# A four-layer attention and expert kernel: output projection inside the attention's stage, shared expert beside routing, weights quantised beside expert blocks, filler products on TensorE

## The diff under test

- Filler products (`stay_busy`: bfloat16 products into a PSUM bank that nothing reads) stand in TensorE's stream ahead of waits: in `normalise`, routing, at the start of the expert blocks, in nearest context, and at the end of the combine of `e0`.
- The output projection is in the attention's own block. VectorE adds tiles 0 to 5, inverts the last sums, adds tiles 6 to 11, divides the last chunk, and adds the last four tiles.
- The shared expert runs within the routing of `e1`, its weights loaded during the normalise ahead of it; its hidden tiles lie in `xn`, the kept down weights in the storage of the stage's input.
- All FP4 weights are loaded in the routing of `e0` and quantised in 18 rounds of 256 columns, one behind each pair of its expert blocks; they are turned in the combine of `e0`.
- The result is stored in six pieces within the combine of `e3`, which no longer takes statistics.

```diff
+    def stay_busy(to, count):
+        columns = to.shape[-1] // P
+        for _ in range(count):
+            nc.tensor.matmul(to.rearrange("p (a c) -> p a c", c=P), ident_h[:], bcast(ones_h[:], 1, columns), start=True, stop=True)
...
+                    if stats_of_xn is None:
+                        stay_busy(idle[:], 5 if stats is not None else 16)
                     for t in range(T if stats_of_xn is None else 0):
...
+                        if router is None:
+                            stay_busy(idle[:, 0:2 * P], 1)
...
-                        for s in range(GROUPS + 3):
+                        for s in range(GROUPS + 1):
...
+                        for t in range(6):
+                            add(t)
+                        invert(CHUNKS - 1)
+                        for t in range(6, (B - 1) * TB):
+                            add(t)
+                        divide(CHUNKS - 1)
+                        for t in range((B - 1) * TB, T):
+                            add(t)
+                        statistics(T - 1)
...
+                        def project(t):
+                            if t < 3:
+                                pe.wait_ge(max_done, HEADS * TB)
+                            else:
+                                pe.wait_ge(added, t - 2)
+                            pe.wait_ge(y_made, (t // TB + 1) * KC)
+                            for k in range(KC):
+                                last = nc.tensor.matmul(bank[t % 3][:, 0:D], yT[:, k, t * P:(t + 1) * P], w.o1[:, k, :],
+                                                        start=(k == 0), stop=(k == KC - 1))
+                            last.then_inc(out_made, 1)
+
                         for k in range(TB):
                             values(GROUPS - 1, k)
-            project_tokens(f"{tag}o", yT, w.o1, x)
+                        for t in range(T):
+                            project(t)
...
                         def _(pe):
                             beside.turn(pe)
+                            pe.wait_ge(used, T * TOP - 4)
+                            stay_busy(idle[:], 24)
...
+                        if result is not None:
+                            tiles = result.rearrange("b (t p) d -> p (b t) d", p=P)
+                            STORES = ((0, 4), (4, 8), (8, 12), (12, 14), (14, 15), (15, 16))
+                            for lo, hi in STORES:
+                                sp.wait_ge(used, hi * TOP)
+                                sp.dma_start(tiles[:, lo:hi, :], into[:, lo:hi, :]).then_inc(stored, 16)
+                            sp.wait_ge(stored, 16 * len(STORES))
...
-                            if beside is not None and n % 8 == 0 and n // 8 < len(matrices):
-                                beside.round(dve, n // 8)
...
# routing, TensorE
+                    if beside is not None:
+                        for b in range(2):
+                            beside.gate(pe, b)
+                            beside.up_product(pe, b)
+                    if beside is None:
+                        stay_busy(idle[:], 20)
                     pe.wait_ge(step, 4)
...
                     last.then_inc(counted, 1)
+                    if beside is not None:
+                        beside.down(pe, 0)
+                        beside.gate(pe, 2)
+                        beside.up_product(pe, 2)
+                        beside.down(pe, 1)
+                        beside.gate(pe, 3)
+                    if beside is None:
+                        stay_busy(idle[:], 44)
                     pe.wait_ge(hot, 3 * TOP)
...
                     last.then_inc(token_made, 1)
+                    if beside is not None:
+                        beside.up_product(pe, 3)
+                        for b in (2, 3):
+                            beside.down(pe, b)
...
# routing, VectorE
+                    if beside is not None:
+                        for b in range(2):
+                            beside.hidden(dve, b)
                     dve.wait_ge(counted, 1)
...
+                    if beside is not None:
+                        dve.wait_ge(summed, 1)
+                        beside.add(dve, 0)
                     for k in range(TOP):
                         nc.vector.tensor_tensor(place_hot[k][:], bcast(place[k][:], 2, P), bcast(const("iota128"), 1, T),
...
+                    if beside is not None:
+                        beside.hidden(dve, 2)
+                        beside.add(dve, 1)
                     dve.wait_ge(token_made, 1)
...
# expert blocks
+                    stay_busy(gp[:, 0:4, :].rearrange("p f c -> p (f c)"), 30)
                     turn_rows(0, 0, 1)
...
+                        if rounds is not None and not last_block:
+                            rounds.round(dve, i)
...
# kept blocks
+                    stay_busy(gu[0][:], 14)
                     turn_rows(0)
...
# nearest context, TensorE
+                    stay_busy(idle[:], 16)
                     pe.wait_ge(step, B + 3)
...
+                    stay_busy(idle[:], 3)
                     pe.wait_ge(c_copied, 1)
...
                     for b in range(B):
+                        stay_busy(idle[:], 4)
                         pe.wait_ge(hot, b + 1)
...
+                        stay_busy(idle[:], 2)
                         pe.wait_ge(hot_copied, b + 1)
...
         def round(self, dve, i):
-            dve.wait_ge(self.loaded, 16 * sum(2 if m < 2 else 1 for m in self.matrices))
-            flat = self.rows[self.matrices[i]][:].rearrange("p a b -> p (a b)")
-            quantise(dve, [(flat, flat, flat.shape[1], self.bufs, self.quantised, None)], self.steps, i * QUANT_STEPS)
+            chunk = self.rows[:, bass.ds(i, 1), :].rearrange("p a d -> p (a d)")
+            dve.wait_ge(self.loaded, 16 * 5)
+            if positive(i):
+                dve.wait_ge(self.quantised, i)
+            quantise(dve, [(chunk, chunk, D, self.bufs, self.quantised, None)], self.steps, i * QUANT_STEPS)
...
-                sp.dma_start(out.rearrange("b (t p) d -> p (b t) d", p=P), x[:]).then_inc(stored, 16)
-                sp.wait_ge(stored, 16)
```

More of the change, by code:

```diff
@@ L300, in normalise @@
             with nc.Block() as block:
-                if arriving is not None:
+                if arriving is not None or early:
                     @block.sync
                     def _(sp):
-                        sp.wait_ge(*arriving)
+                        if arriving is not None:
+                            sp.wait_ge(*arriving)
+                        for dst, source, loaded in early:
+                            sp.dma_start(dst, source).then_inc(loaded, 16)
                 @block.vector
@@ L1526, in experts @@
             token = tmp("token", [P, ROUTED], U32)
[L1527 to L1530, removed]
+            if beside is not None:
+                beside.begin(st)
             if shared:
@@ L1536, in experts @@
                     kept_gu = s2.enter_context(nc.sbuf_tensor(f"{tag}_kgu", [P, E, KC, 2 * F], F32))
[L1537 to L1542, removed]
-            else:
-                blocks(tag, w_gate, w_up, w_down, F, NB, E, owner, token)
+                    kept_d = x[:].rearrange("p t d -> p (t d)")[:, 0:E * F // P * D].rearrange("p (e f d) -> p e f d", e=E, d=D)
+                    fills = [[(kept_gu[:, e, :, at:at + F], m[e].rearrange("(k p) f -> p k f", p=P))
+                              for e in range(E) for at, m in ((0, w_gate), (F, w_up))],
+                             [(kept_d[:, e], w_down[e].rearrange("(f p) d -> p f d", p=P)) for e in range(E)]]
+                    with ExitStack() as s3:
+                        beside_route = SharedExpert(s3, f"{tag}s", *shared, F, into, fills, kept)
+                        with ExitStack() as s4:
+                            lp = s4.enter_context(nc.psum_tensor(f"{tag}_lp", [P, T, NE], F32))
+                            normalise(f"{tag}n", x, xn, rms_weight, (lp, wr, E), st6, early=beside_route.weights)
+                            route(tag, lp, E, wt, slot, owner, token, bias, x, outer, beside_route)
+                    kept_blocks(tag, kept_gu, kept_d, (kept, 16 * len(fills[0] + fills[1])), F, NB, E, owner, token)
+            else:
+                with ExitStack() as s2:
+                    lp = s2.enter_context(nc.psum_tensor(f"{tag}_lp", [P, T, NE], F32))
+                    normalise(f"{tag}n", x, xn, rms_weight, (lp, wr, E), st6)
+                    route(tag, lp, E, wt, slot, owner, token, bias, x, outer, rows=beside)
+                blocks(tag, w_gate, w_up, w_down, F, NB, E, owner, token, beside)
             with ExitStack() as s2:
@@ L1548, in experts @@
                 got = s2.enter_context(nc.sbuf_tensor(f"{tag}_got", [P, RING, D], F32))
-                used = sem("used")
+                used, stored = sem("used"), sem("stored")
                 if beside is not None:
-                    beside, matrices = beside
-                    beside.begin(s2, matrices)
```

(154 more changed lines are left out.)

129 lines of the change are left out of this document (34 added, 95 removed).

## The program it belongs to

```python
# [n0, a0] cross attention with softmax over 64 context rows, 16 heads
# [e0]     x += top-2-of-8 experts, hidden 704:  down(silu(x @ gate) * (x @ up))
# [n2, a1] cross attention with an exponential feature map
# [n3, r3, l1] latent attention, causal softmax over 512 keys, 16 heads
def mla(xn, ...):
    ...
    y = jnp.einsum('bhqk,bkhd->bqhd', probs, v).reshape(B, S, H)
    return y @ W_o
# [e1]     shared expert + top-2-of-7 experts, hidden 256
def moe(xn, ...):
    shared = silu(xt @ Wg_s) * (xt @ Wu_s) @ Wd_s
    scores, idx = jax.lax.top_k(jax.nn.sigmoid(xt @ W_router + routing_bias), TOPK)
    ...
    return (shared + combined).reshape(B, S, H)
# [n5, c2] nearest context row by cosine, added
# [n6, f2] feed-forward of hidden 704; activations and weights quantised to FP4 in blocks of 16
def fp4_linear(x, w):
    return jnp.einsum('bsk,nk->bsn', fp4_quant_dequant(x), fp4_quant_dequant(w))
# [n7, a3] cross attention with softmax
# [e3]     x += top-2-of-8 experts, hidden 512
```

## The kernel as it stood

| | |
|---|---|
| median of 3 executions | 2018.45 us (2017.01 to 2020.21) |
| the profiled execution | 2018.32 us, its span 2016.5 us |
| TensorE products busy | 1542.4 us (76% of the span) |
| VectorE busy | 980.5 us (49%) |
| ScalarE busy | 448.5 us (22%) |
| GpSimd busy | 404.7 us (20%) |
| mean granted TensorE clock | 0.88 |

### One profiled run, no edit

One profiled execution on the slowest core, in us unless ns is written; L12 is line 12 of the kernel. 1 busy time (PEld: TensorE's weight loads), 2 busy tenths in 40 slices (PEclk: granted clock), 3 DMA queues, 4 the chain that ended last, 5 costly groups with the idle time before them and its releaser, 6 DMA issues. The chain is left out here.

```text
span 2016.5 us, 32563 instructions
## 1 busy us (share of the span) xinstructions
PE 1542.4 (76%) x11116; PEld 1155.8 (57%) x11148; DVE 980.5 (49%) x2313; ACT 448.5 (22%) x1001; POOL 404.7 (20%) x650
## 2 busy tenths in 40 slices
PE   3884999999239959699864899356998595799980
PEld 2653888888129934355432455244665473689970
DVE  4454222222677666766454233546886555222224
ACT  1331111111024421355510111032221232001100
POOL 1102111110620001111102144510221200322215
PEclk9996999999569979899976899656999798799995
DMA  3104989988300006334105023300000001699974
GB/s 118 43 2 150 306 293 301 303 299 262 100 18 0 0 0 159 92 104 112 41 6 167 19 79 79 96 26 1 0 0 0 1 2 43 225 316 319 315 246 125
DMA packets 163022, 240.37 MB, mean 119 GB/s; under 512 B 19952, under 2 KB 110384, under 8 KB 162800
## 3 DMA queue, kind: packets, MB, share of 16 engines
q1 hardware_dynamic: 152752, 211.34, 32.7%
q0 software_dynamic: 10176, 27.80, 5.3%
HBM read 208.93 MB, written 30.15 MB: 119 GB/s over the span
## 5 line engine op out<-in xcount | busy, mean ns | idle before, releaser
L1295 DVE TENSOR_REDUCE l1a_nm<-l1a_sc 128x1 f32<-128x512 f32 (+3 forms) x256 | 107.3, 483 | 53.4 <-PE l1a_sc L1412 53.4
L1988 PE MATMUL e0b_gp<-e0b_xT,e0b_wgu 128*128 128x128 f32 x936 | 116.7, 282 | 2.4 <-DVE e0b_hT L2057 1.3
L1988 PEld LDWEIGHTS e0b_gp<-e0b_xT,e0b_wgu 128*128 128x128 f32 x936 | 109.3, 194 | 15.2 <-issue 12.3
L2009 PE MATMUL e0b_yp<-e0b_wd,e0b_hT 128*128 128x256 f32 x468 | 115.1, 388 | 0.6 <-issue 0.6
L1570 POOL DMA_INDIRECT e_got<-y_slots,e_slot x96 | 100.1, 1043 | 71.1 <-issue 53.3
L2038 ACT ACTIVATE e0b_sg<-e0b_gp 128x640 f32<-128x640 f32 x78 | 33.5, 481 | 287.0 <-PE e0b_gp L1988 287.0
L2009 PEld LDWEIGHTS e0b_yp<-e0b_wd,e0b_hT 128*128 128x128 f32 x468 | 82.6, 189 | 21.9 <-issue 13.9
L1988 PE MATMUL e0b_up<-e0b_xT,e0b_wgu 128*128 128x128 f32 x780 | 93.5, 275 | 0.0
L1988 PEld LDWEIGHTS e0b_up<-e0b_xT,e0b_wgu 128*128 128x128 f32 x780 | 90.2, 192 | 0.0
L384 PE MATMUL n_tp<-consts,xn 128*128 128x128 f32 x160 | 29.7, 370 | 73.4 <-DVE xn L338 73.4
L1988 PE MATMUL e3b_gp<-e3b_xT,e3b_wgu 128*128 128x128 f32 x624 | 79.7, 282 | 8.0 <-DMA e3b_wgu<-in_L_ffn_W 7.0
(11 more groups left out here) (529 smaller groups left out, 3369.2 us busy)
## 6 DMA issues: line engine op xcount, KB each, us to landing
e3b_wgu<-in_L_ffn_W SPq DMA_DIRECT2D x78, 512.0 KB, 5.7
e0b_wgu<-in_L_ffn_gate_proj SPq DMA_DIRECT2D x39, 704.0 KB, 4.6
e0b_wgu<-in_L_ffn_up_proj SPq DMA_DIRECT2D x39, 704.0 KB, 6.0
e0b_wd<-in_L_ffn_down_proj SPq DMA_DIRECT2D x39, 640.0 KB, 5.3
e3b_wd<-in_L_ffn_W SPq DMA_DIRECT2D x39, 512.0 KB, 6.8
x_rows<-xn SPq DMA_DIRECT2D x3, 2048.0 KB, 8.3
l_parts<-l1p_split SPq DMA_DIRECT2D x16, 384.0 KB, 3.1
l_stack_k<-l_parts SPq DMA_DIRECT2D x48, 128.0 KB, 2.8
```

What stands on the lines that cost most here:

```text
L1295: nc.vector.tensor_reduce(nm[:, g % 2, q, i:i + 1], sc[q], AX_X, ALU.max, negate=True).then_inc(max_done, 1)
L1988: last = nc.tensor.matmul(dst[:, f, :], wgu[j][:, k, at + f * P:at + (f + 1) * P], xT[j][:, k, :], start=(k == 0), stop=(k == KC - 1))
L2009: last = nc.tensor.matmul(yp[:], hT[j][0:FW[f], f, :], wd[j][0:FW[f], f, :], start=(f == 0), stop=(f == FC - 1))
```

## Forecast, written ahead of the run

The kernel was taken as a row of barrier-separated stages, a change being worth what it takes off its stage. Terms of -8, -27, -5, -10, -3, -12, -8 and -6 sum to -79: 2018 to about 1940 us, range 1918 to 1962.

## On the chip

Run time went down by 3.6%.

| | before | after |
|---|---|---|
| median of 4 executions | 2019.33 us | 1946.12 us (1942.12 to 1953.94) |
| span of the profiled execution | 2016.5 us | 1945.6 us |
| mean granted TensorE clock | 0.88 | 0.927 |
| TensorE products busy | 1542.4 us | 1602.0 us |
| VectorE busy | 980.5 us | 996.2 us |

The ratio is 0.9643, with a 95% interval of 0.9611 to 0.9676: 73 us faster.

A forecast was written before the change was run, and what follows sets the result against it.

The forecast's parts named there:

- the shared expert within the routing of e1: Routing and shared expert of e1: run together they take about 53 us, -27 us.
- Nearest context: Nearest-context stage: doubling the clock halves TensorE's 40.6 us, but VectorE and the fillers leave -12 us.
- Warm starts of other stages: Stages other than nearest context: warm starts take off -8 us.
- Kept blocks of e1 warm: Expert blocks behind the shared expert of e1: they start warm, without their slow first products, -5 us.
- The projection: Behind latent attention: twelve of 16 tiles go into the last division's wait, its steps delayed about 4 us, -8 us.
- The weights: First and second combines: without quantisation both become bare gathers, -10 and -3 us.
- the rounds cost nothing beside the blocks: Expert blocks: eighteen rounds of some 3 us on VectorE beside 16 us block pairs, no cost.
- The store: End of the span: the final store hides but for the last tile, -6 us.

The follow-up runs named there:

- e0: Not a run: an expert stage of the kernel; its blocks and combine took 386.89 us before the change, 378.19 after.
- e1: Not a run: an expert stage with a shared expert; routing and shared expert took 79.06 us before the change, 49.33 after.
- e3: Not a run: the expert stage ending in the final store; blocks, combine and store took 293.84 us before the change, 285.92 after.

## Afterwards

### Why the prediction was right, and which steps of it were off

The change took 73 us off 2019 us. Forecast were 79 us and a time of 1940 us in a range of 1918 to 1962; measured were 1946 us.

**The main cause** is work moved into the waits of another stage, and some 12 us from TensorE's clock. With every filler product taken out the kernel took 1964.0 us, against 2018.8 us for the kernel before timed beside it, and 57 of the 71 us between the two profiled spans were still gained. The largest part is the shared expert within the routing of e1, forecast to take 53 us where the two took 80 one after the other, -27 us. With its products put behind the routing chain in the same block the kernel took 1970.7 us, and that stretch 71.1 us instead of 49.3. So 21.8 us are the overlap, and 8.0 us of the 29.7 gained there go with the early weights, the missing boundary and faster first products.

**Nearest context**, forecast -12 us from a doubled clock: right, -12.4 us, and it is the fillers' doing alone. With all fillers taken out the stage takes 42.98 us, as before the change; with fillers there and nowhere else it takes 30.57 us, as with all. Its granted clock rises from 0.52 to 1.00, and its own products take 16.6 us of TensorE instead of 34.0, as forecast; but how much of that VectorE and the fillers would take back was judged and not added up, so the close hit is partly luck. The fillers show the two levels of the clock:

```profile
156.71 4.48 PE L283 MATMUL e0r_idle<-ones_h,ident_h 128*128 128x512 bf16 x20 [0.30 <-PEq L307]
162.53 9.66 PE L283 MATMUL e0r_idle<-ones_h,ident_h 128*128 128x512 bf16 x44
1270.65 2.29 PE L283 MATMUL n_idle<-ones_h,ident_h 128*128 128x512 bf16 x5 [47.40 <-issue]
```

Twenty in e0's routing took 4.48 us, 224 ns each, and the five at the start of n5, the normalise behind e1, where the clock was down, 2.29 us, 458 ns each. The Trainium skill, on the page "TensorE: Matmul & The Clock Gate", section "Wait — 56ns, not 53.3ns?", gives 426.7 ns between matmuls of 512 columns at 1.2 GHz and 215.7 ns at 2.4 GHz. The trace agrees: the forty-four took 5.18 us more than the twenty, 216 ns for each further one; the 224 and 458 ns also hold the tail of the last product.

**Warm starts of other stages**, forecast -8 us: this step failed. All stages outside the six that the change works on are 0.7 us longer. On one chip the kernel with fillers in nearest context alone took 1949.2 us and the one with all of them 1949.1 us. What they give at one place they take at another: without any filler the kept blocks of e1 were 3.0 us longer, those of e0 1.0 us, the normalise behind e0 1.9 us and what stands ahead of e0's routing 3.0 us (1 us in other runs), but e0's combine was 2.3 us shorter, the normalises ahead of nearest context, FP4 and the last attention (n5, n6, n7) 1.1 to 1.6 us and the FP4 stage 1.7 us, this last for a reason that no run shows. The start of e3's blocks gained nothing from them: up to the combine that stage took 242.9 us before and 241.3 with fillers, but 240.8, 241.3 and 242.1 us in the kernels without fillers there. The trace of the kernel after, at the end of e0's combine and in n6:

```profile
554.15 0.41 DVE L1616 BATCH_NORM_STATS2 stats<-x 128x6 f32<-128x256 f32 x1
557.35 0.19 DVE L323 TENSOR_TENSOR n_mean<-stats 128x16 f32<-128x16 f32 x1 [2.78 <-PEq L1572]
1319.61 0.69 PE L396 MATMUL n_tp<-consts,xn 128*128 128x128 f32 x2 [4.08 <-DVE xn L348]
1320.10 0.42 PE L283 MATMUL n_idle<-ones_h,ident_h 128*128 128x256 bf16 x1
1320.31 0.63 PE L396 MATMUL n_tp<-consts,xn 128*128 128x128 f32 x2
```

VectorE was done with the combine at 554.56 and waited 2.78 us for TensorE's 24 fillers. In n6 the sixteen fillers ended 4.08 us before the first tile arrived, the clock was down again (0.50 granted from 1319.6 to 1324.6), and one more filler between any two transposes, each a pair of 0.63 us, made the stage 1 us longer (16.3 us against 15.3).

**Kept blocks of e1 warm**, forecast -5 us because the shared expert ahead of them leaves the engine warm: over-sized, they gained 2.2 us, and the reasoning was wrong too. The first two rows are of the kernel without fillers, the last of the one with them:

```profile
1097.06 0.69 PE L2196 MATMUL e1b_xp<-consts,e1b_xb 128*128 128x128 f32 x2 [6.00 <-DMA e1b_xb<-x_rows,e1b_index]
1098.46 3.77 PE L2204 MATMUL e1b_gu<-e_kgu,e1b_xT 128*128 x4 [0.71 <-DVE e1b_xT L2269]
1094.86 1.98 PE L2204 MATMUL e1b_gu<-e_kgu,e1b_xT 128*128 x4 [0.72 <-DVE e1b_xT L2269]
```

Without fillers TensorE waits 6.00 us for the first gathered rows there and its first four products take 3.77 us, as slow as the 3.78 us before the change, where the shared expert stood ahead of these blocks too. With fillers they take 1.98 us, but the first of them starts 6.8 us into the stage instead of 5.5.

**The projection**, forecast -8 us (twelve of sixteen tiles moved into the wait for the last division, which comes about 4 us later for it): -8.0 us, by two errors that cancel. From the last output copy to the last division it is 15.4 instead of 13.9 us, so 1.5 us later and not 4. Left out was that TensorE falls to 1.2 GHz in the 5.23 us wait ahead of the last four tiles: their additions come up to 1.7 us apart, while those in the kernel before, once its clock was up, came 0.86 us apart. With the division put ahead of all sixteen tiles the kernel took 1952.6 us and this stretch 5.1 us more. That the sum came out to the tenth is luck as well: with its code unchanged the stretch took 212.0 to 215.0 us in other profiles.

**The weights**, whose quantisation left two combines, forecast -10 and -3 us: -7.8 and -2.7 us, counted from the first gather to the next stage. Without fillers the first combine took 43.05 us instead of 45.36, which would make it -10.1; the fillers at its end took back the rest. That the rounds cost nothing beside the blocks was right: 300 us of blocks hold 2147 products with or without them, VectorE 72 or 128 us busy, and without fillers e0's blocks took 333.8 us with the rounds and 333.8 before. By the traces most of the old cost lay on GpSimd and not in VectorE's own time; the forecast took it from the lengths of the combines and named no engine. The instructions of the gathers alone, in the combines of e0 and e1, before and then after:

```profile
core 0: us, DVE busy (x) POOL busy (x), PEclk, DMA share, GB/s
510.00:567.00 57.00, 15.27 (x32) 37.01 (x32) 0.53 0.34 102
1276.00:1325.00 49.00, 15.41 (x32) 32.84 (x32) 0.52 0.35 103
508.00:557.30 49.30, 15.52 (x32) 30.24 (x32) 0.58 0.30 88
1225.00:1270.60 45.60, 15.51 (x32) 30.27 (x32) 0.51 0.31 94
```

The 32 gathers stand one behind the other, and their issue took 6.8 and 2.6 us less of GpSimd, close to what the combines gained. In the kernel before, an indirect gather issued beside a two-input operation of the quantisation took 1.49 us, and up to 2.27, instead of 0.95:

```profile
524.84 2.27 POOL L1570 DMA_INDIRECT e_got<-y_slots,e_slot x1 [0.30 <-issue]
529.10 1.49 POOL L1570 DMA_INDIRECT e_got<-y_slots,e_slot x1 [0.30 <-issue]
529.81 1.76 DVE L2403 TENSOR_TENSOR f2w_q<-f2w_q,f2w_q 128x1536 f32<-128x1536 f32 x1
```

In the kernel after no gather of a combine takes over 0.98 us. The Trainium skill, on the page "SBUF — State Buffer", section "Who interferes with whom", has a VectorE instruction with two SBUF inputs contend with a GpSimd instruction that reads SBUF; these durations agree with it, though no run isolated it.

**The store**, forecast -6 us because all but its last tile hides in the combine: the end of the span lies 2.2 us behind the last addition instead of 9.0, so -6.8 us. This and the split of the combines are read from the traces, not from a run of their own.

By the spans 70.9 us were gained, 8 less than forecast: the warm starts and the kept blocks were forecast 9 us too large and the weights 2.5, the shared expert and the store 3.5 us too small. The warm starts are here the 0.7 us lost outside the six stages against 0.9 and 1.6 us gained by the blocks of e0 and e3, whatever gave these.

### What to carry to other kernels

Work that needs an idle engine is worth most when it is put into a long chain on another: here 44 us of TensorE work went into a routing chain of 29 us for an added 20. Fillers that hold the clock up paid in the one stage with many short waits and much slow work behind each (42.98 to 30.57 us). They lost where they ended long before the work came (4.08 us, and the clock was down again) and where they outlasted it (2.78 us of waiting for them). Price a moved tail at the clock that its own wait leaves: the last four projected tiles took 0.42 us a product instead of 0.22. And ask what vector work placed beside a chain of gathers does to the gathers: here those beside it took 1.3 to 2.3 us instead of 0.95.

### What the runs showed that was not expected

- Outside nearest context a higher mean granted clock bought nothing: 0.928 with all fillers and 0.906 with nearest context's alone, at 1949.1 and 1949.2 us.
- The first sixteen gate products of e3's blocks took 2.05 instead of 3.78 us and the sixteen behind them 1.95 instead of 2.51 us, but the stretch to the first gather of the combine shrank by only 1.6 us (242.9 to 241.3), and kernels without fillers there did as well. Later products wait for weights still on their way, 2.15 us ahead of the sixteen at 1686.31, which then take 3.49 instead of 1.95 us, so an earlier start is given back.
